# A four-layer graph network: dense edge tables, row places found once, wide scatter rows, regrouped node work and ordered src rows in attention

**Profile.** How to read it: one execution, slowest core, us unless ns; L and a number is a source line. 1 busy time by engine, 2 the same in 40 slices (tenths; PEclk the granted TensorE clock), 3 DMA queues, 4 the chain that set the end, 5 groups by cost and what they waited for, 6 DMA issues and landing times. The chain is left out here.

```text
span 8787.5 us, 143631 instructions
## 1 busy us (share of the span) xinstructions
PE 5933.3 (68%) x31280; PEld 4071.3 (46%) x31280; DVE 5299.4 (60%) x12820; ACT 4183.0 (48%) x9706; POOL 6275.4 (71%) x5706
## 2 busy tenths in 40 slices
PE   0222259999666667888879999300655555599998
PEld 0222247777333335666668888300333333255554
DVE  1111123333555556777745556687777777799999
ACT  0000013333677776777745555576222222167777
POOL 1777777777677776777767777201777777789999
PEclk9555579999888888999989999655777777799999
DMA  8444458888889988888867777798122222144443
GB/s 298 135 143 146 147 183 267 273 276 275 285 306 312 312 304 291 302 310 308 299 202 246 252 254 254 282 406 335 57 60 62 64 65 65 54 145 144 146 144 122
DMA packets 1063801, 1874.55 MB, mean 213 GB/s; under 512 B 186482, under 2 KB 222308, under 8 KB 1063633
## 3 DMA queue, kind: packets, MB, share of 16 engines
q1 hardware_dynamic: 867430, 1532.66, 50.1%
q0 software_dynamic: 163072, 287.61, 11.5%
q10 hardware_dynamic: 33178, 52.92, 1.8%
HBM read 1148.17 MB, written 771.58 MB: 218 GB/s over the span
## 5 line engine op out<-in xcount | busy, mean ns | idle before, releaser
L992 POOL DMA_INDIRECT hop_raw<-agg_b,idx_g x784 | 845.7, 1079 | 292.8 <-issue 273.4
L805 PE MATMUL ps<-ident,s_g 128*128 128x128 f32 x392 | 106.9, 426 | 1169.9 <-DMA s_h<-xa,idx_t 1169.9
L764 POOL DMA_INDIRECT s_g<-xa,idx_g x392 | 384.3, 980 | 651.2 <-DVE idx_t L877 534.0
L654 PE MATMUL ps<-ident,s_g 128*128 128x128 f32 x392 | 109.0, 433 | 781.3 <-DMA s_g<-in_x_dram,idx_g 781.3
L805 PEld LDWEIGHTS ps<-ident,s_g 128*128 128x128 f32 x392 | 68.7, 213 | 1190.1 <-DMA s_h<-xa,idx_t 1024.1
L605 POOL DMA_INDIRECT s_g<-in_x_dram,idx_g x392 | 397.1, 1013 | 220.4 <-issue 122.7
L718 DVE TENSOR_TENSOR s_y<-ps,inv_count 128x512 f32<-128x512 f32 x98 | 67.8, 692 | 799.5 <-PE ps L666 799.5
L1175 DVE TENSOR_TENSOR s_y<-ps,s_x 128x512 f32<-128x512 f32 x196 | 135.6, 692 | 684.2 <-PE ps L1131 684.2
L992 POOL DMA_INDIRECT mix_raw<-agg_a,idx_g x392 | 424.5, 1083 | 141.7 <-issue 131.5
L1001 POOL DMA_INDIRECT agg_b<-mix_rows,idx_s x392 | 426.4, 1088 | 131.6 <-issue 117.3
L2072 POOL TENSOR_TENSOR inv_root<-f_var,minus_half 128x12 f32<-128x12 f32 x204 | 478.2, 2344 | 56.2 <-DVE f_var L2212 56.2
(11 more groups left out here) (283 smaller groups left out, 21024.5 us busy)
## 6 DMA issues: line engine op xcount, KB each, us to landing
hid<-s_y SPq DMA_DIRECT2D x392, 256.0 KB
agg_a<-zeros ACTq DMA_DIRECT2D x196, 256.0 KB, 2.7
agg_b<-zeros SPq DMA_DIRECT2D x196, 256.0 KB, 3.9
s_c<-keep_row SPq DMA_DIRECT2D x196, 256.0 KB
s_h<-agg_a SPq DMA_DIRECT2D x196, 256.0 KB, 3.4
acc_e<-hop_out SPq DMA_DIRECT2D x196, 256.0 KB
hop_nag<-agg_b SPq DMA_DIRECT2D x196, 256.0 KB, 5.2
hop_nacc<-hid SPq DMA_DIRECT2D x196, 256.0 KB
```

The lines of the kernel that those rows point to most:

```text
L654: last = nc.tensor.transpose(ps[s % 2][:, j * P:(j + 1) * P], rows(raw[:, s, :])[:, j, :], ident[:, :])
L764: nc.gpsimd.indirect_dma_start(rows(rows_in[:, s, :])[:, j, :], None, table[:, :], bass.IndirectOffsetOnAxis(ap=index[:, s, j:j + 1], axis ...
L805: last = nc.tensor.transpose(ps[0][:, j * P:(j + 1) * P], rows(xs[:, s, :])[:, j, :], ident[:, :])
L992: nc.gpsimd.indirect_dma_start(rows(raw[:, s, :])[:, j, :], None, from_table[:, :], bass.IndirectOffsetOnAxis(ap=idx_g[:, s, j:j + 1], axi ...
```

**Old kernel.**

| stage (window, us) | length us | TensorE | VectorE | ScalarE | GpSimd |
|---|---|---|---|---|---|
| set-up 0 to 215 | 215 | 13.9 | 38.2 | 4.2 | 30.2 |
| second hop, nodes of layer 0, 1210 to 2310 | 1100 | 1044.8 | 368.7 | 410.3 | 816.2 |
| fourth hop, 3395 to 4455 | 1060 | 885.0 | 754.5 | 769.8 | 815.0 |
| fifth hop, nodes of layer 2, 4455 to 5560 | 1105 | 1089.4 | 638.8 | 575.4 | 774.0 |
| norm over the nodes, 5560 to 6090 | 530 | 14.5 | 434.8 | 354.1 | 19.6 |
| last stage, 7655 to 8787 | 1132 | 1027.1 | 1089.7 | 842.1 | 1055.2 |

**Computes.**

```python
# x: 100000 x 128 f32; 50000 edges, sorted by dst; src is uniform, dst is crowded to small indices
def _sage_conv(x, edge_index, W_l, W_r, b):                      # layer 0, applied twice
    agg = segment_sum(x[src], dst, n) / maximum(cnt, 1.0)[:, None]
    return agg @ W_l + x @ W_r + b
# L0: sage_conv(relu(sage_conv(x)))
# L1: h = relu(x @ W1 + b1); m = mean over the edges of h[src]
#     relu(relu(h @ W_self + m @ W_neigh + b_sage) @ W2 + b2)
# L2: hp = relu(x @ W_pool + b_pool); mx = segment_max(hp[src]) (0 without edges)
#     h = relu(l2norm(x @ W_self1 + mx @ W_neigh1 + b1)); relu(h @ W_self2 + mean(h[src]) @ W_neigh2 + b2)
# L3: attention of 8 heads: softmax over the edges of each dst of Q[dst].K[src]*scale + edge_bias[type],
#     sum of a * V[src], then @ Wo + bo, a layernorm, a GELU feed-forward, a layernorm
x = layernorm(x + L0(x)); x = layernorm(x + L1(x)); x = layernorm(x + L2(x)); return layernorm(x + L3(x))
```

**Change tried.** Every edge finds once the place at which its source node's row stands in the order of the edges. The first hop scatters into `T1`, whose rows are 4 words wider and carry the place of the edge that wrote them; the edges' gather from `T1` brings the place along, and it is kept in `src_place`. From then on edge stages write results to dense edge tables `R2` to `R5` and gather from those. A stage with only edge work follows the first hop and another the second scatter. Two hops' results are scattered together as one row of 256 words, into `T23` and into `T45`; these tables are filled with their default rows during the first hop. The seven stages between the set-up and the last one are: first hop; edges of layer 0; nodes of layer 0 with edges; edges of layer 1; all node work of layer 1 with edges of layer 2; all node work of layer 2 with its edges' end, which stores the source rows for attention in order; attention, which loads those rows transposed and gathers destination rows only. In attention the reciprocal is taken after a transpose, of one value for each edge and head, and spread again.

```diff
...
+        T1 = dram("T1", [NP, T1W])
+        T23 = dram("T23", [NP, 2 * D])
+        T45 = dram("T45", [NP, 2 * D])
+        R2, R3, R4, R5 = (dram(f"R{k}", [EP + P, D]) for k in (2, 3, 4, 5))
...
+                    nc.vector.memset(fill1[:, :, 0:D], 0.0)
+                    nc.vector.memset(fill1[:, :, D:T1W], float(EP)).then_inc(o_zeros, 1)
...
+        def gather_only(pool, q, raw, from_table, used):
+            slots = raw.shape[1]
+            def body(t):
+                for s in range(NS):
+                    t.value(q["idx"], s)
+                    for name in used:
+                        t.value(q[name], s - slots)
+                for s in range(NS):
+                    if t.valid(s):
+                        pool.wait_ge(s_tp, 4)
+                        t.passed(q["idx"], s)
+                        for name in used:
+                            t.passed(q[name], s - slots)
+                        for j in range(G):
+                            nc.gpsimd.indirect_dma_start(
+                                raw[:, s % slots, j, :], None, from_table[:, :],
+                                bass.IndirectOffsetOnAxis(ap=idx_g[:, s % 4, j:j + 1], axis=0)).then_inc(q["gath"][s], 16)
+            turns(pool, NS, E_UNITS, body)
+        def gather_and_scatter(pool, q, raw, rows_out, from_table, to_table, used, late, ready=("sidx", "rows")):
...
+        def hop_first_phase(x_table, to_table):
+            q = take(E_UNITS, ["idx", "tr", "cp", "scan", "post", "sidx", "rows"], [], [("keep", 16), ("saved", 16)], [("gath", 64), ("scat", 64)])
...
+                                sp.dma_start(unit_rows(T45, t.i * (NS * UNIT) + (2 * s + k) * UNIT), fill45[:, :]).then_inc(s_zero, 16)
...
+                                    act.dma_start(unit_rows(T23, t.i * (NS * UNIT) + (2 * s + k) * UNIT), fill23[:, :]).then_inc(s_zero, 16)
...
+                                place = row_place[:, bass.ds(t.row(u, G), G)].unsqueeze(2).to_broadcast([P, G, T1W - D])
+                                nc.vector.tensor_copy(out_rows[:, u % 4, :, D:T1W], place)
...
+        def edges_l0_phase():
+            q = take(E_UNITS, ["idx", "lin", "place", "hid", "acc", "out", "scan", "scale", "post", "rows"],
+                     [], [("xt", 16), ("keep", 16), ("sacc", 16), ("srow", 16)], [("gath", 64)])
...
+                    gather_only(pool, q, raw, T1, ["lin", "place"])
...
+                                nc.vector.tensor_copy(src_place[:, bass.ds(t.row(u, G), G)], raw[:, u % NS, :, D]).then_inc(q["place"][u], 1)
...
+        def hop_l0_phase(x_table, acc_table):
+            q = take(N_UNITS, ["ntr", "ncp", "nlin", "nhid", "nacc", "nsum"], [("x", 16), ("ag", 16), ("st", 16)])
+            q.update(take(E_UNITS, ["idx", "z", "bn", "sd", "rs", "sh", "y", "tr", "cp", "lin", "hid", "scan", "post", "rows", "sidx"],
...
+                    gather_and_scatter(pool, q, raw, out_rows, R2, T23, ["z"], LATE, ("sidx", "rows", "first"))
...
+                                sp.dma_start(out_rows[:, u % 4, :, 0:D], R2[bass.ds(te.row(u, UNIT), UNIT), :].rearrange("(p j) f -> p j f", j=G)).then_inc(q["first"][u], 16)
...
+        def edges_l1_phase():
+            q = take(E_UNITS, ["idx", "lin", "hid", "mix", "add", "z", "bn", "sd", "rs", "sh", "y", "tr", "cp", "pool", "msg", "scan", "post", "rows"],
+                     [], [("ht", 16), ("xr", 16), ("keep", 16), ("sxr", 16), ("sxt", 16), ("srow", 16)], [("gath", 64)])
...
+                    gather_only(pool, q, raw, R3, ["lin"])
...
+        def hop_l2_phase(acc_table, to_table):
+            q = take(N_UNITS, ["nz", "nbn", "nsd", "nrs", "nsh", "ny", "ntr", "ncp", "nlin", "nhid", "mlin", "mhid", "mmix", "madd", "mz",
+                               "mbn", "msd", "mrs", "msh", "my"],
+                     [("acc", 16), ("first", 16), ("second", 16), ("st", 16)])
+            q.update(take(E_UNITS, ["idx", "lin", "sum", "bn", "sq", "ss", "max", "sd", "inv", "norm", "tr", "hid", "scan", "scale", "post", "rows",
+                                    "sidx", "acc_e", "out"],
+                          [], [("xt", 16), ("keep", 16), ("est", 16), ("half", 16), ("estr", 16)], [("gath", 64), ("scat", 64)]))
...
+                    gather_and_scatter(pool, q, raw, out_rows, R4, T45, ["sum"], LATE, ("sidx", "rows", "half"))
...
+                                load_part(sp, t, h, T23, 0, rows(n_a2[:, h, :]), q["first"])
...
+                                load_part(sp, t, n, T23, D, rows(n_a3[:, n % 4, :]), q["second"])
...
+                            n = h - 2
+                            if t.valid(n):
+                                t.passed(q["nbn"], n)
+                                t.passed(q["nsh"], n - 4)
+                                norm_root(q, "nsd", n, stat_values(n_stats, n, 2), n_sd[:, n % 4, :])
+                            n = h - 12
+                            if t.valid(n):
+                                t.passed(q["mbn"], n)
+                                t.passed(q["msh"], n - 4)
+                                norm_root(q, "msd", n, stat_values(m_stats, n, 2), m_sd[:, n % 4, :])
+                            n = h - 14
+                            if t.valid(n):
+                                t.passed(q["msh"], n)
+                                t.passed(q["st"], n - 4)
+                                norm_pieces(q, "my", n, n_z[:, n % NS, :], n_out[:, n % 4, :], m_rs[:, n % 4, :], m_sh[:, n % 4, :])
+                            n = h - 7
+                            if t.valid(n):
+                                t.passed(q["mlin"], n)
+                                t.passed(q["mmix"], n - 2)
+                                nc.scalar.activation(m_hid[:, n % 2, :], ps[6][:, :], ACT.Relu, bias=col["L1_b_sage"][:, 0:1]).then_inc(q["mhid"][n], 1)
+                            n = h - 6
+                            if t.valid(n):
+                                t.passed(q["nlin"], n)
+                                t.passed(q["mlin"], n - 2)
+                                nc.scalar.activation(n_hid[:, n % 2, :], ps[5][:, :], ACT.Relu, bias=col["L1_b1"][:, 0:1]).then_inc(q["nhid"][n], 1)
+                            n = h - 5
+                            if t.valid(n):
+                                t.passed(q["ntr"], n)
+                                t.passed(q["nlin"], n - 2)
+                                nc.scalar.copy(n_xT[:, n % 2, :], ps[4][:, :]).then_inc(q["ncp"][n], 1)
...
+                                norm_pieces(q, "ny", n, n_acc[:, n % NS, :], n_y[:, n % NS, :], n_rs[:, n % 4, :], n_sh[:, n % 4, :])
...
+        def layer_2_phase(x_table, to_table):
+            q = take(N_UNITS, ["ntr", "ncp", "nlin", "nrel", "nsq", "nss", "nmax", "nsd", "ninv", "nacc", "nsum", "vz", "vbn", "vsd", "vrs", "vsh", "vy"],
+                     [("x", 16), ("ag", 16), ("st", 16)])
+            q.update(take(E_UNITS, ["idx", "add", "z", "bn", "sd", "rs", "sh", "y", "tr", "cp"],
+                          [], [("eacc", 16), ("exr", 16), ("est", 16)], [("gath", 64)]))
...
+                                        raw[:, s, j, :], None, R5[:, :],
...
+                            n = h - 1
+                            if t.valid(n):
+                                t.passed(q["nlin"], n)
+                                t.passed(q["nacc"], n - 4)
+                                nc.scalar.activation(n_rel[:, n % 4, :], ps[2 + n % 2][:, :], ACT.Relu).then_inc(q["nrel"][n], 1)
+                                t.passed(q["nss"], n - 2)
+                                nc.scalar.activation(n_sq[:, n % 2, :], ps[2 + n % 2][:, :], ACT.Square).then_inc(q["nsq"][n], 1)
+                            if t.valid(h):
+                                t.passed(q["ntr"], h)
+                                t.passed(q["nlin"], h - 2)
+                                nc.scalar.copy(n_xT[:, h % 2, :], ps[0][:, :]).then_inc(q["ncp"][h], 1)
+                            u = half(h, 8)
+                            if u is not None and te.valid(u):
...
+                                norm_pieces(q, "vy", n, n_z[:, n % NS, :], n_out[:, n % 4, :], v_rs[:, n % 4, :], v_sh[:, n % 4, :])
...
+                            sp.dma_start(xsT[:, s, :], unit_t(src_t, t, s)).then_inc(q["xst"][s], 16)
...
-                                t.passed(q["cs"], s - 1)
-                                for j in range(G):
-                                    last = nc.tensor.transpose(ps[0][:, j * P:(j + 1) * P], rows(xs[:, s, :])[:, j, :], ident[:, :])
...
+                                t.passed(q["sum"], u)
+                                t.passed(q["rec"], u - 1)
+                                transposes(ps[0], rows(sT[:, u % 4, :])).then_inc(q["ends"][u], 1)
+                            u = s - 4
+                            if t.valid(u):
+                                t.passed(q["wide"], u)
+                                t.passed(q["norm"], u - 1)
```

(84 more changed lines are left out.)

2107 lines of the change are left out of this document (1026 added, 1081 removed).

**Outcome.** Change in run time: -3.8%.

The change makes the kernel faster: 8453.85 us, the median of 4 runs (8441.01 to 8464.84), beside 8789.69 us for the kernel before (4 runs, 8785.36 to 8800.92). The ratio is 0.9616, with a 95% interval of 0.9599 to 0.9632. The profiled execution has a span of 8452.2 us at a mean granted clock of 0.865.

A forecast was written before the change was run, and what follows sets the result against it. GpSimd's indirect DMAs were taken to bound most edge stages, ScalarE the two heavy node stages. Terms of 220, 1050, 530, 1100, 600, 1630, 1200, 1050 and 1140 us sum to 8520 us, range 8280 to 8790.

The forecast's parts named there:

- The cost of a DMA-bound stage: First hop, layer 0's edges and nodes: GpSimd's indirect DMAs set the time, 1050, 530 and 1100 us.
- Attention: Attention stage: 784 DMAs and no long reciprocal on VectorE, so GpSimd's 1.33 us a DMA holds, 1050 us.
- Layer 1's edges: Stage of layer 1's edges: TensorE, GpSimd and DMA each want over 500 us, so 600 us.
- The two heavy node stages: Layer 1's nodes with layer 2's edges, and layer 2's nodes: ScalarE's work of 1560 and 1140 us gives 1630 and 1200.
- The waits on top: Two heavy node stages: waits raise ScalarE's 1560 us to 1630 and its 1140 us to 1200.
- The forecast's rival: Two heavy node stages: engines overlap badly, 1800 and 1350 us, kernel 8850 us; no chance of its own given.
- the 784 DMAs: Whole kernel: indirect DMAs fall from 5096 to 4312, at 1.27 us each worth 1000 us.
- the norm stage: Separate norm stage over the nodes: the change removes its 530 us, but the node work moves to other stages.

**Why the prediction was right in its sum and wrong in four of its terms.**

**What was forecast.** 8520 us, faster, with a range of 8280 to 8790; measured were 8453.85 us. Direction and range held. The forecast is a sum of one term for each stage of the kernel after: set-up, first hop (the first of the five neighbour sums), layer 0's edges, layer 0's nodes, layer 1's edges, layer 1's nodes, layer 2's nodes, attention, last stage. The sum held better than its terms: two stages took 260 and 90 us more than forecast, two took 195 and 155 us less, and the other five together 68 us less. That +350 and -350 cancel is luck.

**The main cause of the gain.** GpSimd issues 4312 indirect DMAs (gathers and scatters of 128 rows) instead of 5096, at about 1.3 us each wherever nothing else binds. It shows where the DMAs go without new node work: attention gathers only destination rows and loads the source rows in order, and falls from 1570 to 1310 us, which is 260 of the 336 us gained. With the gathers given back unused, 392 in attention and 392 in layer 0's edges, attention took 1545 us, layer 0's edges 1042 instead of 537, and the kernel 9223.96 us in one run, more than before the change. So 235 of attention's 260 us go with its gathers, and 25 with the rest of its change, the short reciprocal among it.

**The cost of a DMA-bound stage: right.** The forecast took 1.27 to 1.33 us an indirect DMA from the kernel before, and more where the DMA system is busy (1085 us for 784 at a share of 0.89). It got 1050, 530 and 1100 us for the first hop, layer 0's edges and layer 0's nodes; they took 1058, 537 and 1095, that is 1.35, 1.37 and 1.40 us each. The fills of the two wide tables, 206 MB, nearly hid beside the first hop's DMAs: this stage took 28 us more than before, at a DMA share of 0.80 where the forecast had nearly 0.9.

**Attention: wrong.** The step was that without the long reciprocal and a third of the DMAs GpSimd's issue would set the stage, 1050 us; it took 1310. What was counted was each engine's work, and no path. The new way of the reciprocal goes from VectorE to TensorE, VectorE, ScalarE, TensorE and VectorE again, and in ScalarE's program its spread stood ahead of the copy of the next destination rows. That closed a ring, a chain of waits that comes back to its start, of 13.3 us for a unit of 512 edges: difference, Exp, both scans, reciprocal, spread, copy, product, scores. With the spread moved behind that copy, and nothing else changed, attention took 1097 us and the kernel 8273.12. So the term of 1050 us would have been near right for another order of the same instructions, and the change left some 180 us lying there. Even then an indirect DMA took 1.40 us, not the 1.33 of the forecast.

**Layer 1's edges: too low by 90 us.** The forecast had 600 us for TensorE, GpSimd and the DMAs together; it took 690 us. The change has every edge gather by the place of its source node, and a node without incoming edges got the place EP, one single default row. There are 50000 edges and 100000 nodes, and sources are drawn evenly from all nodes, so about half of them or more are such nodes, and as many of the rows gathered from a dense table are the same 512 bytes. The packets of these gathers held their DMA engines for 349 ns each, and ScalarE and VectorE stood 167 and 155 us of 400 for stores of their tiles to land. With the default place spread over 128 equal rows a packet took 126 ns, the stage 588 us and the kernel 8310.54 us. The table's size was not the point: nothing but that place was changed. The Trainium skill (DMA: Bandwidth & Descriptors, Issuing engines are not separate DMA queues) says that DMAs of all issuing engines end on the same 16 DMA engines and interleave there. By that rule slow reads of GpSimd's gathers can delay the stores that SyncE issued, and the trace agrees: ScalarE's wait for the store of its tile was 167 us in 400, and with 128 default rows it is gone.

**The two heavy node stages: too high by 195 and 155 us.** The forecast multiplied ScalarE's instructions by their mean times, 0.488 us for a normalised piece of 128x128, and had 1560 us of ScalarE's time for layer 1's nodes. The row that it read said otherwise: 509 pieces were busy 208.9 us, 0.41 us each, since a piece begins before the one ahead has ended. In the kernel after:

```profile
L731 ACT ACTIVATE hop_ny<-hop_nacc,hop_nsh,hop_nrs 128x128 f32<-128x128 f32 x668 | 277.2, 499 | 0.0
```

668 pieces in 277.2 us are 0.415 us each, at a mean of 499 ns. The same holds between instructions of different kinds. Added up by count and mean time over the whole stage, ScalarE's 3234 instructions make 1571 us, which is the forecast's 1560; but they were busy 1237 us, since each begins 0.1 us, on average, before the one ahead has ended. In layer 2's nodes they add up to 1129 us, the forecast's 1140, and were busy 868. The waits on top went the other way: the forecast had 70 and 60 us of them, and ScalarE was idle for 198 and 177 us. So in these two terms, too, one error partly hid another. The forecast's rival, 1800 and 1350 us for these stages, did not come. Nor did ScalarE alone bind layer 2's nodes, as the forecast had it. It was busy 0.83 of that stage (and 0.86 of layer 1's nodes), the highest share of any engine, but one TensorE step, the sum of the squares, moved a turn later, with the same work for all engines, took the stage from 1045 to 970 us. The Trainium skill (Perfetto Trace Analysis, Identifying the Most-Contended Engine) has the engine with the highest occupancy optimised first; here that is ScalarE, whose work stayed as it was (865 us), and the gain came from a wait of TensorE. For DMAs the same section wants the use of HBM's bandwidth in place of the busy share; the trace agrees: at a share of 0.94 the stage still had room, 296 GB/s beside 320 with that step moved.

**Where the rest of the expected gain went.** The forecast put 1000 us on the 784 DMAs, and 530 on the norm stage removed. In the hops this is 392 fewer DMAs, some 500 us, and the norm stage of 526 us, about 1026 us in all; the five hop and node stages together became only 108 us shorter. Before the change the node work of layers 0 to 2 ran beside GpSimd's DMAs, each such hop of 784 taking 1037 to 1134 us. Now two stages outlast their DMAs: layer 1's nodes take 1435 us for 784 DMAs, and layer 2's nodes 1045 us for 392 DMAs, which take 537 us alone in layer 0's edges. The data that they move explain little of it: with 51 MB left out, layer 2's nodes took 1042 us instead of 1045, and with 51 MB left out of layer 1's nodes these took 1413 instead of 1435. For layer 2's nodes 75 us of it is the wait just named. What binds layer 1's nodes, beyond ScalarE's 1237 us of work, stays open; TensorE's longest wait there, 258 us in 1200, is for VectorE's addition of the bias, and no run changed it.

**What to carry to other kernels.**

Price a stage by the longest ring of waits through the engines' program orders as well as by the busiest engine: walk one unit through the new code, and see which instruction of the next unit stands behind it on each engine. Take the cost of instructions that follow one another without a gap as busy time over count, not as the mean of one; ScalarE's means added up to 1571 us where it was busy 1237. Where many rows of an index point to one default, give them many equal defaults; that was worth 143 us here.

**What the hardware showed that was not expected.**

- Reads of one and the same 512-byte row of HBM by indirect gathers are slow: 349 ns a packet of 2 KB when about half of the rows or more were that one, 126 ns with 128 copies. That these reads stand in line at one place of the memory is the likely reading; only the effect of the address is shown.
- A DMA share of 0.94 at 296 GB/s was no bound: with 51 MB less the stage of layer 2's nodes kept its length, 1042 beside 1045 us, and with a wait of TensorE removed instead it moved 320 GB/s.
- In attention's ring TensorE's granted clock falls, and the slower product lies in the ring. Windows of the kernel after, within one turn (length; busy us and count of TensorE, its weight loads, VectorE, ScalarE, GpSimd; granted clock, DMA share, GB/s):

```profile
6301.00:6303.00 2.00, 2.00 (x14) 1.29 (x12) 2.00 (x5) 0.66 (x2) 1.39 (x3) 1.00 0.83 252
6303.00:6305.00 2.00, 0.12 (x1) 0.00 (x0) 2.00 (x2) 0.49 (x1) 1.61 (x2) 1.00 0.34 100
6305.00:6307.00 2.00, 0.00 (x0) 0.00 (x0) 1.84 (x7) 1.09 (x3) 0.94 (x1) 1.00 0.17 51
6307.00:6308.00 1.00, 0.37 (x1) 0.38 (x2) 0.00 (x0) 1.00 (x3) 0.13 (x1) 0.89 0.08 29
6308.00:6309.00 1.00, 1.00 (x2) 0.36 (x2) 0.00 (x0) 0.09 (x1) 0.89 (x1) 0.50 0.00 0
6309.00:6311.00 2.00, 2.00 (x3) 0.34 (x1) 0.75 (x1) 0.00 (x0) 1.50 (x2) 0.50 0.11 30
```

TensorE worked at the granted clock of 1.00 (2.4 GHz) up to 6303.1, stood idle for 4.5 us, and in the product after that the granted clock fell to 0.50 (1.2 GHz): its two instructions took 1.96 us, where the same shape had taken 1.02 us at the full clock. With the spread of the reciprocal moved and the ring opened by it, the mean clock of the stage rose from 0.81 to 0.91.
